# Causal attention in a macaron block: query-row softmax against a max pass and transposed scores, and a later load of shared weights

### What is the reference?

```python
def reference(x, ...):                     # x: 8 x 2048 x 1024, f32
    x = x + 0.5 * ffn(layernorm(x))        # 32 experts, 4 per token, plus 2 shared
    h = layernorm(x)
    q, k, v = h @ wq, h @ wk, h @ wv       # 1024 -> 128 each
    s = where(causal, q @ k.T / sqrt(128), -inf)
    x = x + (softmax(s) @ v) @ wo          # 128 -> 1024
    x = x + 0.5 * ffn(layernorm(x))        # the same weights again
    return x
```

### What does the change do?

The projections of a group of four tiles are issued inside the merge, two tiles behind the transposes, and ScalarE copies them out. The attention takes two passes of scores. In the first, with query rows on the partitions and the mask added by a matmul with the identity, VectorE reduces each block of rows to its negated maximum. The maxima are split in a high and a low bf16 part, transposed and spread into `mshift`. In the second pass the scores are computed transposed, 128 keys by up to 512 queries in 40 blocks, `mshift` is added by another matmul, ScalarE takes exp, and two matmuls accumulate the context and the sums; VectorE divides once for each group of 512 queries. GpSimd's wait ahead of the shared weights and the constants is on the last quarter of x in place of the second. PSUM is declared as two tensors of four banks.

```diff
+    spool = sb("spool", [128, 2048], F32)
+    spool_b = spool[:, :].bitcast(BF16)
+    atr = [spool_b[:, 512 * i:512 * (i + 1)] for i in range(8)]
+    mshift = sG[0:32, 0:T]
+    hilo = hfm[:, 0:32]
+    mT = hfm[0:32, 128:256]
+    diag2 = hfm[0:32, 256:272]
...
-    maskc = sb("maskc", [128, 128], F32)
+    maskq = sb("maskq", [128, 128], BF16)
+    maskk = sb("maskk", [128, 128], BF16)
...
-    pGU = [psum(f"pgu{i}", [128, 512], F32) for i in range(4)]
...
+    pA = psum("pa", [128, 2048], F32)
+    pB = psum("pb", [128, 2048], F32)
+    pGU = [pA[:, 512 * i:512 * (i + 1)] for i in range(4)]
+    pD0 = pB[:, 0:512]
+    pD1 = pB[:, 512:1024]
+    pT = pB[:, 1024:1536].bitcast(BF16)
+    pX = pB[:, 1536:2048]
+    pXb = pX.bitcast(BF16)
+    pS = (pA, pB)
...
+    pCtx = (pD0, pD1)
+    pSum = (pTf, pX)
...
-    def pe_attention(te):
-        te.wait_ge(S["ln_cp"], 2 * TT)
+    def pe_proj(te, nt):
+        te.wait_ge(S["ln_cp"], TT + 4 * (nt + 1))
         te.wait_ge(S["s_w"], 64)
         for w, wb_ in enumerate((wqb, wkb)):
-            for nt in range(NNT):
...
+            if nt >= 1:
+                te.wait_ge(S["at_pc"], 3 * nt + w - 2)
+            for kk in range(KC):
+                i_ = te.matmul(pGU[w][:, 0:NTW], wb_[:, 128 * kk:128 * (kk + 1)],
+                               xfm[:, T * kk + NTW * nt:T * kk + NTW * (nt + 1)],
+                               start=(kk == 0), stop=(kk == KC - 1))
             i_.then_inc(S["at_pj"], 1)
+        if nt >= 1:
+            te.wait_ge(S["at_pc"], 3 * nt)
+        for ts_ in range(4):
+            t = 4 * nt + ts_
+            for kk in range(KC):
+                i_ = te.matmul(pGU[2][:, 128 * ts_:128 * (ts_ + 1)],
+                               xfm[:, T * kk + 128 * t:T * kk + 128 * (t + 1)],
+                               wvb[:, 128 * kk:128 * (kk + 1)],
+                               start=(kk == 0), stop=(kk == KC - 1))
+        i_.then_inc(S["at_pj"], 1)
+
+    def pe_at_max(te):
         te.wait_ge(S["at_pc"], 12)
         for qi in range(TT):
-            pe_at_scores(te, qi)
-            if qi >= 1:
-                pe_at_ctx(te, qi - 1)
-        pe_at_ctx(te, TT - 1)
+            ps = pS[qi % 2]
+            if qi >= 2:
+                te.wait_ge(S["at_m"], qi - 1)
+            for b in range(qi // 4 + 1):
+                w = min(512, 128 * (qi + 1) - 512 * b)
+                te.matmul(ps[:, 512 * b:512 * b + w], qfm[:, 128 * qi:128 * (qi + 1)],
+                          kfm[:, 512 * b:512 * b + w], start=True, stop=(b < qi // 4))
+            te.matmul(ps[:, 128 * qi:128 * (qi + 1)], ident[:, :], maskq[:, :],
+                      start=False, stop=True).then_inc(S["at_mx"], 1)
+        te.wait_ge(S["at_hl"], 1)
+        te.transpose(pT[0:32, 0:128], hilo, ident[:, :]).then_inc(S["at_mt"], 1)
+        te.wait_ge(S["at_mr"], 1)
+
+    def pe_at_score(te, n):
+        G, j = ATB[n]
+        n0 = max(0, 128 * (j - 4 * G))
+        ps = pGU[n % 4][:, n0:512]
+        if n >= 4:
+            te.wait_ge(S["at_e"], n - 3)
+        te.matmul(ps, kfm[:, 128 * j:128 * (j + 1)], qfm[:, 512 * G + n0:512 * (G + 1)],
+                  start=True, stop=False)
+        i_ = te.matmul(ps, ones128[0:32, :], mshift[:, 512 * G + n0:512 * (G + 1)],
+                       start=False, stop=(j < 4 * G))
+        if j >= 4 * G:
+            i_ = te.matmul(pGU[n % 4][:, n0:n0 + 128], ident[:, :], maskk[:, :],
+                           start=False, stop=True)
+        i_.then_inc(S["at_s"], 1)
+
+    def pe_at_ctx(te, n):
+        G, j = ATB[n]
+        n0 = max(0, 128 * (j - 4 * G))
+        te.wait_ge(S["at_e"], n + 1)
+        if j == 0 and G >= 2:
+            te.wait_ge(S["at_n"], G - 1)
+        te.matmul(pCtx[G % 2][:, n0:512], vtm[:, 128 * j:128 * (j + 1)],
+                  atr[n % 8][:, n0:512], start=(j == 0), stop=(j == 4 * G + 3))
+        te.matmul(pSum[G % 2][:, n0:512], ones128[:, :], atr[n % 8][:, n0:512],
+                  start=(j == 0), stop=(j == 4 * G + 3)).then_inc(S["at_c"], 1)
+
+    def pe_attention(te):
+        pe_at_max(te)
+        for n in range(len(ATB) + 2):
+            if n < len(ATB):
+                pe_at_score(te, n)
+            if n >= 2:
+                pe_at_ctx(te, n - 2)
+        te.wait_ge(S["at_n"], 4)
...
-    def pe_at_scores(te, qi):
...
-    def pe_at_ctx(te, qi):
...
             if inv == 0:
                 for t in range(TT):
                     pe_ln_tile(te, 1, t)
+                    if t % 4 == 1 and t > 4:
+                        pe_proj(te, t // 4 - 1)
+                pe_proj(te, 3)
                 pe_attention(te)
...
     def dve_attention(v, dv):
-        for i in range(12):
...
         for qi in range(TT):
-            dve_at_soft(v, dv, qi)
-            if qi >= 1:
-                dve_at_ctx(v, qi - 1)
-        dve_at_ctx(v, TT - 1)
+            v.wait_ge(S["at_mx"], qi + 1)
+            v.tensor_reduce(out=mxn[:, qi:qi + 1], in_=pS[qi % 2][:, 0:128 * (qi + 1)],
+                            axis=AX.X, op=ALU.max, negate=True).then_inc(S["at_m"], 1)
+        v.wait_ge(S["at_m"], TT)
+        k = dv(v.tensor_copy(out=hilo[:, 0:TT], in_=mxn[:, :]))
+        v.wait_ge(dv.sem, k)
+        k = dv(v.tensor_tensor(out=mlo[:, :], in0=mxn[:, :], in1=hilo[:, 0:TT],
+                               op=ALU.subtract))
+        dv(v.tensor_tensor(out=diag2, in0=ident[0:32, 0:TT], in1=ident[0:32, TT:2 * TT],
+                           op=ALU.add))
+        v.wait_ge(dv.sem, k)
+        v.tensor_copy(out=hilo[:, TT:2 * TT], in_=mlo[:, :]).then_inc(S["at_hl"], 1)
+        v.wait_ge(S["at_mt"], 1)
+        k = dv(v.tensor_copy(out=mT, in_=pT[0:32, 0:128]))
+        v.wait_ge(dv.sem, k)
+        v.tensor_tensor(out=mshift.rearrange("p (t q) -> p t q", t=TT),
+                        in0=mT.unsqueeze(1).broadcast_to([32, TT, 128]),
+                        in1=diag2.unsqueeze(2).broadcast_to([32, TT, 128]),
+                        op=ALU.mult).then_inc(S["at_mr"], 1)
+        for G in range(4):
+            v.wait_ge(S["at_c"], ATC[G])
+            if G >= 1:
+                v.wait_ge(S["at_n"], G)
+            k = dv(v.reciprocal(out=rsc[:, :], in_=pSum[G % 2]))
+            v.wait_ge(dv.sem, k)
+            v.tensor_tensor(out=ctxfm[:, 512 * G:512 * (G + 1)], in0=pCtx[G % 2],
+                            in1=rsc[:, :], op=ALU.mult).then_inc(S["at_n"], 1)
...
-    def dve_at_soft(v, dv, qi):
...
-    def dve_at_ctx(v, qi):
...
+                if n == 1 and u % 4 == 1 and u > 4:
+                    act_proj(s, u // 4 - 1)
...
+    def act_proj(s, nt):
+        for i, dest in enumerate((qfm, kfm, vtm)):
+            s.wait_ge(S["at_pj"], 3 * nt + i + 1)
+            s.copy(out=dest[:, 512 * nt:512 * (nt + 1)],
+                   in_=pGU[i][:, 0:512]).then_inc(S["at_pc"], 1)
+
     def act_attention(s):
-        for qi in range(TT):
...
+        for n, (G, j) in enumerate(ATB):
+            n0 = max(0, 128 * (j - 4 * G))
+            s.wait_ge(S["at_s"], n + 1)
+            if n >= 8:
+                s.wait_ge(S["at_c"], n - 7)
+            s.activation(out=atr[n % 8][:, n0:512], in_=pGU[n % 4][:, n0:512],
+                         func=AF.Exp, scale=SCALE_ATT).then_inc(S["at_e"], 1)
...
                 act_ln(s, 1)
+                act_proj(s, 3)
                 act_attention(s)
...
-        g.wait_ge(S["s_x1"], 16)
+        g.wait_ge(S["s_x3"], 16)
         for a in range(2):
             g.dma_start(out=wT_sb[2 * a][:, :], in_=wsh_in[a]).then_inc(S[f"w_sh{a}"], 16)
         n = Tick(S["s_pool"])
         n(g.memset(ident[:, :], 0.0))
-        n(g.memset(maskc[:, :], 0.0))
+        n(g.memset(maskq[:, :], 0.0))
+        n(g.memset(maskk[:, :], 0.0))
...
+        n(g.affine_select(out=maskk[:, :], in_=maskk[:, :], compare_op=ALU.is_ge,
+                          fill=NEG_BIG, base=0, pattern=[[1, 128]], channel_multiplier=-1))
...
+    ATB = [(G, j) for G in range(4) for j in range(4 * G + 4)]
+    ATC = [sum(4 * g + 4 for g in range(G + 1)) for G in range(4)]
```

More of the change, by code:

```diff
@@ L46 @@
     "mg_ld0", "mg_ld1", "mg_acc",
-    "at_pj", "at_pc", "at_sc", "at_nms", "at_ex", "at_rs", "at_tr", "at_tc",
-    "at_cx", "at_cs", "at_ct", "at_cc", "at_o", "at_oc",
+    "at_pj", "at_pc", "at_mx", "at_m", "at_hl", "at_mt", "at_mr",
+    "at_s", "at_e", "at_c", "at_n", "at_o", "at_oc",
     "y_st",
@@ L109, in build_program @@
                           for a in range(4))
-    arow2 = [xln[:, 0:T], sG[:, 0:T]]
-    aT = hfm[:, 0:T]
-    ctxscr = sb("ctxscr", [128, 128], BF16)
+    spool = sb("spool", [128, 2048], F32)
[5 more added lines that the diff above has]
+    diag2 = hfm[0:32, 256:272]
     rwT = sb("rwT", [128, KC * 32], BF16)
@@ L139, in build_program @@
     rzero = sb("rzero", [128, NSCHED], F32)
[L140 to L144, removed]
+    mxn = sb("mxn", [128, TT], F32)
+    mlo = sb("mlo", [128, TT], F32)
+    rsc = sb("rsc", [128, 512], F32)
     xtail = xfm[:, 12288:16384].bitcast(F32)
@@ L183, in build_program @@
```

(44 more changed lines are left out.)

### Where does the old version spend its time?

How to read it: one execution, slowest core, us unless ns; L and a number is a source line. 1 busy time by engine, 2 the same in 40 slices (tenths; PEclk the granted TensorE clock), 3 DMA queues, 4 the chain that set the end, 5 groups by cost and what they waited for, 6 DMA issues and landing times.

```text
span 2846.5 us, 31191 instructions; the slowest of 8 cores (2759.4 to 2846.5 us)
## 1 busy us (share of the span) xinstructions
PE 1853.5 (65%) x9930; PEld 896.2 (31%) x9930; DVE 967.9 (34%) x1757; ACT 521.0 (18%) x834; POOL 791.2 (28%) x798
## 2 busy tenths in 40 slices
PE   0578865898999897513333478967767777768700
PEld 0333332443444343201222233323333333334300
DVE  1584311221222121286345775311211112112156
ACT  0501111221222121122112500111111212112200
POOL 2000132454555454100000000034444444445300
PEclk9989976777778777655555589988988999889855
DMA  9105289998889989877100103299898899895688
GB/s 215 53 1 88 42 173 180 206 191 179 179 181 191 186 177 183 199 264 195 28 1 12 49 1 60 41 167 189 173 189 172 179 196 187 165 179 127 148 282 315
DMA packets 128365, 422.79 MB, mean 149 GB/s; under 512 B 60867, under 2 KB 60995, under 8 KB 110290
## 3 DMA queue, kind: packets, MB, share of 16 engines
q0 software_dynamic: 102288, 328.51, 58.9%
q1 hardware_dynamic: 25922, 92.28, 9.3%
HBM read 1361.18 MB, written 117.44 MB: 519 GB/s over the span
## 4 chain that ended last, share of the span: by engine, by line
PE 37%; DMA 33%; DVE 16%; issue 7%; another core or an unknown queue 2%; ACT 2%; POOL 2%; DVEq 1%; SPq 0%; ACTq 0%; POOLq 0%
DMA xln<-xln_d,rowi 19%; DMA xg<-xln_d,rowi 9%; PE pgu L342 7%; PE pd L317 7%; PE pgu L333 7%; DVE x_sb L774 4%; DMA wT<-pout_d 4%; PE pd L279 4%; PE pgu L263 3%; PE pgu L253 2%; PE pt L294 2%; DMA xln_d<-xln 1%; PE px L303 1%; DVE bnscr L466 1%
## 5 line engine op out<-in xcount | busy, mean ns | idle before, releaser
L991 POOL DMA_INDIRECT wT<-wch,idxwi x288 | 287.9, 1000 | 592.2 <-PE pt L294 219.4
L983 POOL DMA_INDIRECT xln<-xln_d,rowi x128 | 129.7, 1013 | 845.2 <-issue 444.0
L317 PE MATMUL pd<-wT,hfm 128*128 128x512 bf16 x1152 | 334.4, 443 | 13.1 <-DVE hfm L747 10.7
L333 PE MATMUL pgu<-wT,xgT 128*128 128x512 bf16 x1152 | 311.1, 419 | 37.5 <-DVE xgT L739 31.4
L747 DVE COPY hfm<-px 128x512 bf16<-128x512 bf16 x192 | 81.5, 424 | 725.2 <-PE px L303 453.9
L342 PE MATMUL pgu<-wT,xgT 128*128 128x512 bf16 x1152 | 300.3, 408 | 0.0
L760 DVE TENSOR_TENSOR sG<-pgu,sG 128x512 bf16<-128x512 f32 x192 | 132.7, 691 | 326.3 <-PE pgu L342 290.8
L739 DVE COPY xgT<-pt 128x1024 bf16<-128x1024 bf16 x192 | 131.2, 683 | 306.6 <-PE pt L294 294.2
L294 PE MATMUL pt<-ident,xln 128*128 128x128 bf16 x1024 | 90.1, 240 | 214.8 <-DMA xln<-xln_d,rowi 208.8
L900 ACT COPY spool<-pd 128x512 f32<-128x512 f32 x192 | 112.1, 586 | 526.6 <-PE pd L317 512.5
L900 ACT COPY xfm<-pd 128x512 f32<-128x512 f32 x192 | 112.1, 586 | 508.0 <-PE pd L317 475.6
(11 more groups left out here) (174 smaller groups left out, 2033.1 us busy)
## 6 DMA issues: line engine op xcount, KB each, us to landing
wT<-pout_d SPq DMA_DIRECT2D x32, 2048.0 KB, 9.6
wT<-wsh POOLq DMA_DIRECT2D x4, 3072.0 KB, 32.9
x_sb<-x SPq DMA_DIRECT2D x4, 2048.0 KB, 23.8
xln_d<-xln SPq DMA_DIRECT2D x32, 256.0 KB, 2.1
y<-x_sb SPq DMA_DIRECT2D x16, 512.0 KB, 11.0
wT<-wch,idxwi POOLq DMA_INDIRECT x288
xln<-xln_d,rowi POOLq DMA_INDIRECT x128
xfm<-wch,idxwi POOLq DMA_INDIRECT x96
```

Source lines behind the costliest of these rows:

```text
L317: i_ = te.matmul(pD[h2][:, 0:512], hT[k % 2][:, 128 * c:128 * (c + 1)], wL[b][:, o:o + 512], start=(c == 0), stop=(c == IC - 1))
L333: i_ = te.matmul(pGU[k % 2][:, 0:512], xT[:, 128 * kk:128 * (kk + 1)], wL[b][:, 512 * kk:512 * (kk + 1)], start=(kk == 0), stop=(kk == KC ...
L991: g.indirect_dma_start(out=wL[b][:, WCOL[part][0]:WCOL[part][1]], out_offset=None, in_=wch[part], in_offset=IndirectOffsetOnAxis(idxwi[:, ...
```

### How long did it take before?

| what | value |
|---|---|
| time, median of 3 runs | 2846.12 us (2834.02 to 2896.82) |
| the profiled execution's own time | 2848.11 us |
| its span on the slowest core (3) | 2846.5 us |
| spans of the eight cores | 2759.4 to 2846.5 us |
| busy TensorE / VectorE / ScalarE / GpSimd | 65% / 34% / 18% / 28% |
| chain that ended last: TensorE / DMA / VectorE / issue | 37% / 33% / 16% / 7% |

### What did the forecast say?

The prediction took handovers between engines to bound the attention. From 2846 us it subtracted 133 for projections and attention and 10 at the start, giving 2703 us, range 2660 to 2765.

### What happened to the run time?

New time over old: 0.9585, so faster.

The kernel after takes 2720.07 us (median of 4 runs, 2714.02 to 2732.28) against 2842.16 us before: a ratio of 0.9585, interval 0.9535 to 0.9635, by which the kernel after is some 118 us faster. The profiled execution took 2732.28 us, its span on the slowest core, now core 7, is 2730.7 us.

What follows compares the result with a forecast made beforehand.

Steps and rivals of the forecast that it cites:

- The main cause: In the 176 us of attention no engine is near its limit; handovers from one engine to the next, block after block, bound it.
- The sum of the attention: Projections and attention between merge and output: 83 us in place of 216, 133 saved.
- last projections: Behind the merge, the last quarter of the projections stays on the path: about 11 us at the low clock.
- maxima: First pass of scores: 17,408 columns at 685 ns for 512, 23 us, with starts and ends 26.
- shifts: Transposed shifts between the two passes, a chain of small steps: about 5 us.
- second pass: Transposed scores: 136 matmuls at 216 ns, 29 us at full clock, 59 at half; taken as 38.
- last division: VectorE's division at the end of the attention: 3 us on the path.
- Counting nothing for the projections in the merge: About 21 to 35 us of matmuls for 12 tiles find room in the VectorE-busy merge, so no time is added.
- The step at the start: First layer norm: x lands sooner, shortening a store's 26.16 us wait, but constants begin later; 10 us saved, between 0 and 19.
- The clock of the later routed stage: Strongest way to be slower: clock falls from 0.8-0.9 to 0.7, costing some 145 us, ending near 2850; slower 0.02.

### Why was the prediction right, and where it was wrong?

The forecast was 2703 us, 133 us saved in the attention and 10 at the start; measured were 2720.07 us, -129.9 us in the stretch from the end of the merge to the first output matmul, and +5.2 us at the start.

**The main cause was right.** The forecast held that the old attention is bound by handovers from one engine to the next and that the new one is not. The old one was a chain of handovers in which no engine was busy half of the time (VectorE 76 of 176 us); the second pass of the new one has TensorE busy 45 of 45 us. Three steps from the old stretch to the new one were measured as kernels: 222.6 us before; 193.8 with only the projections moved into the merge (-28.8); 154.2 with the new two passes too, but with each block's context matmuls right behind its scores (-39.6); 92.7 with the scores two blocks ahead, as the change has it (-61.5). So, in this order of steps, the largest part is that TensorE no longer waits for exp in each block, and the smaller parts are the work and the steps that the new form leaves out and the projections' place. The last step holds the clock: without the lead the granted clock was 0.50 and the same matmuls were busy 72.3 us, with it 0.84 (most of the pass at 2.4 GHz, the rest at 1.2) and 45.0.

**The sum of the attention was right, its terms less so.** Forecast and measured, in us: last projections 11 and 7.5 (first matmul to the first one of the maxima, on core 7); maxima 26 and 21.0; shifts 5 and 4.1; second pass 38 and 45.4; last division 3 and 4.5. Together 83 and 82.5: the errors cancelled, and it is luck that the sum came so close. (The stretch of 92.7 us has some 10 more, between the merge's last product and the first matmul of the last projections; before it was some 9, and the forecast left both out.) The second pass was mis-sized because 216 ns was taken for all four matmuls of a block. The shift's matmul has 32 rows where the others have 128, and it and the matmul behind it took 0.32 us; with the shift over 128 rows all took 0.22, and the pass 34.9 us.

**Counting nothing for the projections in the merge was right.** The merge took 125.4 us in place of 124.3, with TensorE busy 30 us in it in place of 14; with the projections behind the merge again it took 126.6.

**The step at the start was wrong.** Before, a store of normalised tokens waited 26.16 us. The forecast read this as a wait behind the loads of x, which shared the DMA engines with the shared weights, and expected it to shorten once x landed sooner: 10 us saved. For the kernel before the reading holds: x's last quarter landed at 69.6 us, the store at 70.9. In the kernel after x did land at 32.2 us, but the forecast put at nothing the weights themselves. Issued 12 us later, they landed at 75.3 us in place of 68.0, and the stores now took turns with them: the store landed at 76.1 us and the routing began 5.2 us later than before. With the weights' loads issued only behind the layer norm, and GpSimd's constants where the change has them, a store landed in 2.0 us and the routing began at 91.0 in place of 107.5. The constants did come 12 us later, and with them the first statistics (49.4 in place of 37.0 us); what that adds by itself no run shows. The miss at the start, 15 us (10 saved in the forecast, 5.2 lost), is most of the 17 us between forecast and measurement.

**The clock of the later routed stage did not fall** to the 0.7 of the earlier one, which was the forecast's strongest way to be slower: slices 24 to 37 were granted 0.8 to 0.9 before and after. The 0.7 of the earlier routed stage, from which this risk was taken, is that of core 3; core 7 of the same execution was granted mostly 0.8 to 0.9 there.

### What carries over to other kernels?

When no engine is busy half of a stretch, add up the chain of one round and price the new form by its busiest engine. Here the largest part of the gain (61.5 of 129.9 us) came from issuing the next rounds' work ahead of the wait, and the clock came with it: the same matmuls were granted 0.84 in place of 0.50. A wait named after a DMA says nothing of what the DMA waited for: count the packets of every queue in that window before moving a load, and ask what the moved load will meet in its new place. Moving a wait also moves all that the same engine does behind it, here the constants, behind which the first statistics came at 49.4 in place of 37.0 us.

### What did the hardware show that I had not expected?

A matmul over 32 rows between matmuls over 128 rows costs both it and its successor about 0.1 us (0.32 in place of 0.22 us), since their weight loads are not taken ahead; with 128 rows in all four matmuls of a block, each took 0.22 us and the pass 34.9 us in place of 45.4. In the timeline of the kernel after, the 32-row load starts with its own matmul, and so does the next; between matmuls of 128 rows the load starts with the matmul ahead (start, us, engine, line; the durations overlap, and the price is read from start to start: 0.32 us from the 32-row matmul to the next, then 0.22):

```profile
1406.78 0.09 PEld L407 LDWEIGHTS pa<-sG,ones 32*128 32x128 bf16 x1 [0.42 <-issue]
1406.78 0.38 PE L407 MATMUL pa<-sG,ones 32*128 32x512 bf16 x1
1407.09 0.10 PEld L420 LDWEIGHTS pb<-spool,wT 128*128 128x128 bf16 x1 [0.23 <-issue]
1407.10 0.39 PE L420 MATMUL pb<-spool,wT 128*128 128x512 bf16 x1
1407.11 0.10 PEld L422 LDWEIGHTS pb<-spool,ones 128*128 128x128 bf16 x1
1407.32 0.38 PE L422 MATMUL pb<-spool,ones 128*128 128x512 bf16 x1
```

The Trainium skill ("TensorEngine Tiling (Array Packing)", Key Properties) says that a change of tiling mode drains TensorE; the trace, where the tile goes from 128*128 to 32*128 and back, agrees, with about 0.1 us for each change.

With a wait for exp in each block, TensorE was busy 72.31 of 106.60 us and was granted 0.50 (1.2 GHz) throughout the second pass. Without the waits the same 176 matmuls were busy 44.96 of 45.40 us and granted 0.84.

VectorE's reciprocal of 128x512 from PSUM took 3.36 us, five times the 0.69 us of the product behind it; only the last of the four is on the path.
